# Eight windowed-attention layers of a four-part network: their phases in one program, with the norm and the network between two attention stretches laid out anew

**Trace summary.** One profiled execution on the slowest core, in us unless ns is written; L12 is line 12 of the kernel. 1 busy time (PEld: TensorE's weight loads), 2 busy tenths in 40 slices (PEclk: granted clock), 3 DMA queues, 4 the chain that ended last, 5 costly groups with the idle time before them and its releaser, 6 DMA issues. The chain is left out here.

```text
span 5461.5 us, 198836 instructions
## 1 busy us (share of the span) xinstructions
PE 4916.6 (90%) x79698; PEld 3224.2 (59%) x79698; DVE 3683.0 (67%) x5907; ACT 3530.5 (65%) x7836; POOL 2977.3 (55%) x3701
## 2 busy tenths in 40 slices
PE   3888879998999989998999899998999878798998
PEld 1333357774777557774777567764777534575675
DVE  2777758873887467864888378755877344793883
ACT  3566658873888558873888378864887333673673
POOL 0000058871888368863888188844887000781880
PEclk7899989998999999999999999999999988999998
DMA  2100021110111111111111011110111100110111
GB/s 88 37 26 25 8 67 39 40 38 25 38 39 39 31 31 39 39 31 31 40 39 40 27 34 40 39 39 23 39 39 38 38 1 27 38 35 19 31 35 39
DMA packets 166650, 192.40 MB, mean 35 GB/s; under 512 B 49711, under 2 KB 119244, under 8 KB 164172
## 3 DMA queue, kind: packets, MB, share of 16 engines
q1 hardware_dynamic: 165708, 179.41, 12.2%
HBM read 44.87 MB, written 8.39 MB: 10 GB/s over the span
## 5 line engine op out<-in xcount | busy, mean ns | idle before, releaser
L795 POOL TENSOR_TENSOR arena<-arena 128x1024 f32<-128x1024 f32 x384 | 904.8, 2356 | 17.6 <-DVE arena L729 5.3
L548 PE MATMUL psum<-arena 128*128 128x512 f32 x1536 | 768.5, 624 | 115.5 <-DVE arena L729 55.9
L801 POOL TENSOR_TENSOR arena<-arena,att_rinv 128x1024 f32<-128x1024 f32 x384 | 730.5, 1902 | 56.8 <-POOL arena L795 2.6
L713 ACT ACTIVATE arena<-psum 64x256 f32<-64x256 f32 x1536 | 581.2, 378 | 263.8 <-PE psum L626 248.7
L439 POOL TENSOR_TENSOR arena<-arena,att_scale_qk 128x352 f32<-128x352 f32 x80 | 71.1, 928 | 1228.6 <-PEq L2128 598.9
L737 DVE TENSOR_REDUCE att_ssq<-arena 128x16 f32<-128x1024 f32 x384 | 464.4, 1209 | 138.6 <-ACT arena L659 138.6
L755 DVE TENSOR_REDUCE att_den<-arena 128x8 f32<-128x512 f32 x384 | 263.5, 686 | 432.9 <-ACT arena L690 432.9
L635 PEld LDWEIGHTS psum<-arena 128*128 128x128 f32 x3072 | 410.5, 196 | 190.1 <-issue 175.1
L729 DVE TENSOR_TENSOR arena<-psum,arena 128x512 f32<-128x512 f32 x768 | 490.9, 681 | 0.0
L342 PE MATMUL psum<-hn,ffn_w 128*114 (+3 forms) x972 | 452.5, 617 | 32.4 <-ACT L360 32.4
L548 PEld LDWEIGHTS psum<-arena 128*128 128x128 f32 x1536 | 269.4, 195 | 358.2 <-issue 290.5
(11 more groups left out here) (206 smaller groups left out, 10316.6 us busy)
## 6 DMA issues: line engine op xcount, KB each, us to landing
arena<-arena SPq DMA_DIRECT2D x768, 64.0 KB, 2.0
arena<-arena SPq DMA_DIRECT2D x1536, 32.0 KB, 1.9
arena<-arena SPq DMA_DIRECT2D x128, 128.0 KB, 2.3
arena<-parts SPq DMA_DIRECT2D x384, 32.0 KB
arena<-in_L_wqkv SPq DMA_DIRECT2D x7, 1536.0 KB, 7.2
xres<-xa SPq DMA_DIRECT2D x32, 256.0 KB, 2.3
parts<-arena SPq DMA_DIRECT2D x16, 384.0 KB, 2.9
arena<-in_L_wo SPq DMA_DIRECT2D x7, 512.0 KB, 7.2
```

Of the source, the lines that this page charges most:

```text
L548: mm = nc.tensor.matmul(ps[:, side, :], s.h[:, tile % NT, :], att.wqkv[:, at:at + GW], start=True, stop=True, skip_group_check=True)
L713: ins = nc.scalar.activation(dst, src, ACT.Copy)
L795: nc.gpsimd.tensor_tensor(flat(s.qkr[:, n % 2, :, :]), flat(s.cos[:, :, :]), flat(s.sin[:, :, :]), ALU.add).then_inc(s.s_rotated, 1)
L801: nc.gpsimd.tensor_tensor(qk, qk, s.rinv[:, :].unsqueeze(2).to_broadcast([P, 2 * GH, HD]), ALU.mult).then_inc(s.s_normalised, 1)
```

**Starting point.**

| what | value |
|---|---|
| time, median of 3 runs | 5457.94 us (5451.3 to 5461.81) |
| the profiled execution, its own time | 5463.28 us |
| its span in the trace | 5461.5 us |
| mean granted TensorE clock | 0.947 |
| TensorE busy | 4916.6 us (90%) |
| VectorE, ScalarE, GpSimd busy | 3683.0 (67%), 3530.5 (65%), 2977.3 us (55%) |
| start of the first and of the last of the six attention phases (their table loads) | 732.2 and 3735.8 us |

**Computes.**

```python
for i in range(DEPTH):                                  # 6, then 2 in the last part
    x = attn_layer(shift_tokens(x), Wqkv[i], q_scale[i], k_scale[i], Wo[i]) + x
    x = ffn_layer(shift_tokens(x), ln_g[i], ln_b[i], W1[i], b1[i], W2[i], b2[i]) + x
# ffn_layer: layernorm, 128 -> 2 x 341, a * gelu(gate), 341 -> 128
```

**Change tried.** The layers of one part become one block without barriers or hardware loop: the code of all layers is written out, semaphores count on over the layers. The norm has two banks for turned chunks and one for chunks turned back (bank 2 in the six-layer part, 5 and then 2 in the two-layer part); its chunks stand between the last rounds of the attention units, and each waits for its own four tiles. The network works in 24 tiles (8 chunks by 3 column blocks), with one bank each for gate, value and down product and no surplus products; it begins before the last norm chunk is written. The first q and k product of the next layer stands at tile 19 of the network, its squares and sums at tile 21. The network phase of the third part uses the same new program in a block of its own.

```diff
+FFN_AT = ARENA - 5 * HALF
...
-            return m.psum[:, n % 4, :]
+            return m.psum[:, turned_banks[n], :]
-            return m.psum[:, 4 + n % 4, :]
+            return m.psum[:, back_banks[n], :]
...
+        def earlier(banks, n):
+            return max((i for i in range(n) if banks[i] == banks[n]), default=-CH * before - 1)
...
-            done(pe, s.s_un, n - 4)
+            if not within(n):
+                return
+            done(pe, s.s_un, earlier(turned_banks, n))
+            if banks_ready and n == 0:
+                banks_ready(pe)
+            if tile_ready:
+                tile_ready(pe, PER * n + PER - 1)
...
-            done(pe, s.s_out, n - 4)
+            done(pe, s.s_out, earlier(back_banks, n))
+            if back_ready and n == 0:
+                back_ready(pe)
...
+        def act_body(act, n):
+            act_guess(act, n + 1)
+            act_square(act, n + 2)
+            act_write(act, n - 1)
+        def dve_body(dve, n):
+            dve_newton(dve, n)
+            dve_sum(dve, n + 1)
+            dve_scale(dve, n)
...
-        avals, gates, down = m.psum[:, 0:3, :], m.psum[:, 3:6, :], m.psum[:, 6, :]
+        p_gate, p_value, p_down = m.psum[:, 5, :], m.psum[:, 6, :], m.psum[:, 7, :]
...
+        def pe_gate(pe, k):
+            if not 0 <= k < KS:
+                return
+            if chunk_ready and k % 3 == 0:
+                chunk_ready(pe, k // 3)
+            done(pe, s.s_gate, k - 1)
+            up(pe, p_gate, HID, k).then_inc(s.s_gp, 1)
+        def pe_value(pe, k):
+            if not 0 <= k < KS:
+                return
+            done(pe, s.s_u, k - 1)
+            up(pe, p_value, 0, k).then_inc(s.s_ap, 1)
+        def pe_down(pe, k):
+            if not 0 <= k < KS:
+                return
+            n, c = divmod(k, 3)
+            done(pe, s.s_u, k)
+            if c == 0:
+                done(pe, s.s_x, n - 1, KS // 3)
+            nc.tensor.matmul(p_down, s.w2[0:HC[c], c, :], s.u[0:HC[c], c, :], start=c == 0, stop=True,
+                             skip_group_check=True).then_inc(s.s_down, 1)
+        def pe_body(pe, k):
+            pe_gate(pe, k + 2)
+            pe_value(pe, k + 1)
+            pe_down(pe, k - 1)
...
+        def dve_body(dve, k):
+            dve_gated(dve, k)
+            if k % 3 == 1:
+                dve_add(dve, k // 3 - 1)
...
@@ class Banded
+            if begins(n):
+                att.loaded(pe, begins(n))
...
+                done(pe, ffn.s_x, ffn.TILES // 3 * begins(n) - 1)
...
+            if layer:
+                done(act, ffn.s_x, ffn.TILES // 3 * (layer - 1) + place // 4)
...
+        def early_steps_ended(eng, layer):
+            done(eng, s.s_rotated, (layer + 1) * UNITS - 1)
+            done(eng, s.s_v_copied, (layer + 1) * UNITS - 1)
...
+        def pe_early(pe, layer):
+            pe_qk(pe, layer * UNITS)
+        def dve_early(dve, layer):
+            dve_sums(dve, layer * UNITS)
+            dve_rope(dve, layer * UNITS)
+        def act_stage_early(act, layer):
+            act_stage(act, layer * UNITS)
+        def act_squares_early(act, layer):
+            act_squares(act, layer * UNITS)
+        def act_start(act, layer):
+            act_guess(act, layer * UNITS)
+            act_body(act, layer, -1)
...
@@ def windowed_family
-            with nc.Fori(0, L) as layer:
-                load_ffn = lambda sp: ffn.load(sp, *(t[pre + "_" + n][ds(layer, 1)][0] for n in ("w1", "w2", "vec")))
-                if G == Banded.G:
-                    band.phase(sp_work=load_ffn)
-                else:
-                    pair.phase(sp_work=load_ffn)
-                norm.phase("layer", terms=[(m.center_a, m.xb, False), (m.center_b, m.xb, True)], gain=ffn.vec[:, 0:1],
-                           bias=ffn.vec[:, 1:2], out=m.hn)
-                ffn.phase(m.xb, m.xa, ACT.Gelu, sp_work=load(layer + 1), pool_work=lambda pool: att.scale_tables(pool, loading=True))
+            run = (band if G == Banded.G else pair).program()
+            UNITS, CH, KS = run.units, norm.CH, ffn.TILES
+            def norm_of(layer):
+                return norm.program("layer", terms=[(m.center_a, m.xb, False), (m.center_b, m.xb, True)], gain=ffn.vec[:, 0:1],
+                                    bias=ffn.vec[:, 1:2], out=m.hn, before=layer, turned_banks=(0, 1) * 4, back_banks=run.free_banks,
+                                    banks_ready=lambda eng: run.early_steps_ended(eng, layer),
+                                    back_ready=lambda eng: run.back_bank_free(eng, layer),
+                                    tile_ready=lambda eng, tile: run.tile_added(eng, layer, tile),
+                                    gain_ready=lambda eng: ffn.loaded(eng, layer))
+            def ffn_of(layer):
+                return ffn.program(m.xb, m.xa, ACT.Gelu, before=layer, chunk_ready=lambda eng, n: eng.wait_ge(norm.s_out, CH * layer + n + 1))
+            with nc.Block() as block:
+                @block.sync
+                def _(sp):
+                    for layer in range(L):
+                        for u in range(UNITS):
+                            run.shift(sp, layer * UNITS + u)
+                            if u == 7:
+                                if layer:
+                                    sp.wait_ge(ffn.s_x, CH * layer)
+                                ffn.load(sp, *(t[pre + "_" + n][layer] for n in ("w1", "w2", "vec")))
+                        run.products_ended(sp, layer)
+                        if layer + 1 < L:
+                            att.load(sp, *(ap[layer + 1] for ap in family_arrays(pre)))
+                @block.tensor
+                def _(pe):
+                    run.pe_early(pe, 0)
+                    for layer in range(L):
+                        n, f = norm_of(layer), ffn_of(layer)
+                        for i in range(run.pe_first, UNITS):
+                            run.pe(pe, layer, i)
+                        n.pe_turn(pe, 0)
+                        n.pe_turn(pe, 1)
+                        for i in range(3):
+                            run.pe(pe, layer, UNITS + i)
+                            n.pe_turn(pe, 2 * i + 2)
+                            n.pe_back(pe, 2 * i)
+                            if i < 2:
+                                n.pe_turn(pe, 2 * i + 3)
+                                n.pe_back(pe, 2 * i + 1)
+                        run.pe(pe, layer, UNITS + 3)
+                        n.pe_turn(pe, 7)
+                        n.pe_back(pe, 5)
+                        n.pe_back(pe, 6)
+                        for k in range(-2, KS + 1):
+                            f.pe_body(pe, k)
+                            if k == 0:
+                                n.pe_back(pe, 7)
+                            if layer + 1 < L and k == 19:
+                                run.pe_early(pe, layer + 1)
+                @block.scalar
+                def _(act):
+                    act.preload_act_table_set("natural_log_exp_and_others")
+                    run.act_stage_early(act, 0)
+                    run.act_squares_early(act, 0)
+                    run.act_start(act, 0)
+                    for layer in range(L):
+                        n, f = norm_of(layer), ffn_of(layer)
+                        for i in range(run.act_first, UNITS):
+                            run.act(act, layer, i)
+                        for c in range(-2, 2):
+                            n.act_body(act, c)
+                        run.act(act, layer, UNITS)
+                        for c in range(2, 4):
+                            n.act_body(act, c)
+                        run.act(act, layer, UNITS + 1)
+                        for c in range(4, CH):
+                            n.act_body(act, c)
+                        act.preload_act_table(ACT.Gelu)
+                        for k in range(KS):
+                            f.act_gate(act, k)
+                            if k == 1:
+                                n.act_write(act, 7)
+                            if layer + 1 < L and k == 17:
+                                run.act_stage_early(act, layer + 1)
+                            if layer + 1 < L and k == 21:
+                                run.act_squares_early(act, layer + 1)
+                        if layer + 1 < L:
+                            act.preload_act_table_set("natural_log_exp_and_others")
+                            run.act_start(act, layer + 1)
+                @block.vector
+                def _(dve):
+                    run.dve_early(dve, 0)
+                    for layer in range(L):
+                        n, f = norm_of(layer), ffn_of(layer)
+                        for i in range(run.dve_first, UNITS):
+                            run.dve(dve, layer, i)
+                        for c in range(-1, 2):
+                            n.dve_body(dve, c)
+                        run.dve(dve, layer, UNITS)
+                        for c in range(2, 4):
```

(130 more changed lines are left out.)

462 lines of the change are left out of this document (235 added, 227 removed).

**Forecast.** TensorE was taken to bound norm and network. Six inner boundaries at 28.7 us (172 us), 16 us for each of the two last layers and about 5 for the third part's network sum to 209 us: 5250 us, range 5195 to 5320.

**After the run.** The kernel now needs 0.62% less time.

The changed kernel takes 5424.04 us, median of 5 runs (5420.16 to 5432.15), beside 5457.97 us for the kernel before; the ratio is 0.9938, 95% interval 0.9924 to 0.9951. Of the 209 us that were forecast, 34 came. Its span in the trace is 5423.3 us, 38.2 us shorter than before.

A forecast was written before the change was run, and what follows sets the result against it.

The forecast's parts named there:

- Last rounds and norm: Last value copy to first gelu: dependent steps fit beside 35 us of TensorE work, 13.6 us saved.
- the dependent steps fit beside it: Last value copy to first gelu: other engines' steps hide beside TensorE's 35 us, down from 48.6 us.
- The network: First gelu to last add: TensorE-bound, single banks cost nothing, three surplus gate products go, 2.6 us saved.
- The restart: Last add to next layer's first guess: 15.1 us shrink to about 2.5, 12.5 us saved per inner boundary.
- The feared way to the other side: Network's 216 tiles lose 0.5 us each, norm gains nothing, 75 us kept at layer starts: about 5490 us; slower 0.03.

**Why the prediction was wrong.**

The main cause of the small gain: the norm, given two PSUM banks for turned chunks and one for chunks turned back, ran as a serial chain through all engines, and the last attention rounds, laid between its chunks, lengthened that chain where they were to fill its waits. From the last value copy to the first gelu the changed kernel takes 58.0 us a layer, 9.5 more than before. With the norm put back behind the rounds and given four banks of each kind, and the rest of the change kept but for the waits at the start of norm and network, the stretch takes 44.3 us and the kernel 5301.56 us, 122 us less than the changed kernel. By the traces 108 us of these lie in the eight stretches, and most of the rest in the networks, whose first add comes 14.6 us behind the first gelu instead of 16.4.

Point by point:

- **Last rounds and norm: 13.6 us saved in each of eight layers. Wrong, and the step that failed.** The prediction added TensorE's busy time of both parts, 35 us, and said that "the dependent steps fit beside it". They did not: the stretch grew by 9.5 us in the six-layer part and by 6.0 and 3.5 us in the two layers of the last part, +66 us where -109 were forecast. That difference of 175 us is as large as the distance from 5250 to 5424, but only because two other errors cancel by luck: the restarts saved 47 us more than forecast, and the networks took 27 us more where 21 less were forecast. The failed step is a busy time taken for a duration. TensorE was busy 36.8 of the 48.6 us before already; what sets the length is how far the dependent engines may run ahead of each other, and the change took exactly that away.
- **What made the chain.** There are two rings, both closed once for each chunk. Through the turned banks: scaling of chunk n frees the bank for the product of n+2; its square and its sum follow; and the scaling of n+1 stands behind that sum on VectorE. Through the one bank for chunks turned back: the write of a chunk frees it for the next transposes back, the next product stands behind these on TensorE, its square follows, and the next write stands behind that square on ScalarE. Each takes 4.06 us with TensorE at its higher clock level and up to 5.6 us at the lower. The runs bear out both: a third turned bank alone gave 63 us over six layers, a second bank for the chunks turned back alone 42 us, scaling ahead of the sum alone 31 us over eight. They do not add up (third bank and order together: 67 us). The Trainium skill, page "PSUM — Partial Sum Buffer", section "Summary: rules for kernel authors", asks for a different bank (or at least a different quadrant) where PSUM is read while matmuls run, guarded by semaphores. The kernel keeps to this by its semaphores, and the trace shows the price with two banks: one product of the norm started only behind the scaling that read its bank, after 2.98 us idle. No run here leaves the guard out.
- **Banks against place.** With the few banks kept and the chunks behind the rounds the stretch takes 54.7 us and the kernel 5405.85 us. So, in this order, 10.4 of the 13.7 us between 58.0 and 44.3 are the banks', and 3.3 the interleaving's, which costs where it was to save: squares of the norm stand 11.5 to 12.5 us and 7.5 us apart where an attention round lies between them. Part of these 3.3 us is the clock, and how much was not measured: the granted clock is 0.84 over the interleaved stretch, where behind idle times of 5.3 and 3.0 us the pairs of products go from 0.39 to 0.63 us, and 0.91 with the few banks behind the rounds, where the same rings run at 0.39. The banks' part is not the clock's: with four banks of each kind it is 0.88.
- **The network: bound by TensorE, one bank of each kind costs nothing, 2.6 us saved. Right for the steady part, wrong at the ends.** The adds stand 7.73 us apart before and 7.74 after. But at the start products wait 1.21 and 1.54 us for gelus, one of which stands behind the write of the last norm chunk, and the first add comes 16.4 us behind the first gelu instead of 11.2. At the end the last add comes 3.9 us sooner than its distance of 7.7, more than the 2.6 of the surplus products. At the inner boundaries the early q and k product (1.7 us) lies inside the stretch, and the early rope work on VectorE holds an eviction for 1.5 us. The network takes 69.6 us instead of 65.2, and 64.8 us in the last of the six layers, which has no early work and whose first add comes after 14.6 us.
- **The restart: 12.5 us saved at six boundaries. Right in kind, too small.** It gave 20.7 us at each boundary of the six-layer part and 18.3 in the two-layer part. The forecast left 2.5 us between the last add and the next guess; as table load, squares and sums all moved ahead of the last add, the guess now comes 4.9 us before it. About 3.2 us of it come back as early work inside the network, and 0.5 us in the attention behind it (471.2 us before, 471.7 after, second to sixth layer). This is where the measured gain comes from.
- **The feared way to the other side** was 0.5 us lost in each network tile by single banks and stalls of the written-out code, with no gain at the norm, "whose two banks bind it". The first half did not come: the adds of the steady part keep their distance, and the attention stretches of the second to sixth layer are 0.5 us longer on the mean. The second half did, and worse: it was priced as no gain, and it was a loss of 66 us. Slower than before had been given a chance of 0.03 only; what kept the kernel faster are the restarts.

The sum by these terms: six boundaries' restarts -122, rounds and norm +66, network +27, the third part with its surroundings and the first layer's start -10, together -39 us; the attention stretches add 1, and the spans differ by 38.2.

What stays open: whether interleaving pays with room enough. With the third turned bank and the scaling moved ahead of the sum it still took 50.7 us against 44.3 behind the rounds. In the six-layer part the last rounds use the other four banks, so four of each kind cannot be had between them, and an order in which the transposes back never wait was not tried.

**What to carry to other kernels.**

Before laying two stages into each other, count what the merged order leaves of buffers, not only the busy time of the fullest engine: write down for one chunk which step frees the buffer that the step n+2 needs, and follow it through each engine's order; if the path comes back to the next chunk's step, its length is the time per chunk (here 4.06 to 5.6 us, against 1.70 to 3.6 with four banks of each kind). There can be more than one such path: here a second one, through the single bank for chunks turned back, was equally long. A busy share of 76% in the stretch already says that at a like clock about a quarter is to be had by overlap at most. Removing a restart, by contrast, gave more than forecast, and it needs only a few instructions moved ahead of the boundary.

**What the runs showed of the hardware.**

GpSimd and VectorE get in each other's way for small operations too. In the kernel with the norm behind the rounds, the rope tables are scaled on GpSimd (eight operations of 0.93 us from 1237.91 us) while the norm runs. VectorE's timeline there:

```profile
1237.74 0.16 DVE L257 SCALAR_TENSOR_TENSOR arena<-arena 128x4 f32<-128x4 f32 x1
1237.93 0.92 DVE L260 SCALAR_TENSOR_TENSOR arena<-arena 128x4 f32<-128x4 f32 x1
1238.77 0.67 DVE L243 TENSOR_REDUCE arena<-arena 128x4 f32<-128x512 f32 x1
1239.37 0.67 DVE L268 TENSOR_TENSOR arena<-psum,arena 128x512 f32<-128x512 f32 x1
1239.96 0.66 DVE L253 SCALAR_TENSOR_TENSOR arena<-arena 128x4 f32<-128x4 f32 x1
1240.66 0.86 DVE L257 SCALAR_TENSOR_TENSOR arena<-arena 128x4 f32<-128x4 f32 x1
1241.55 0.85 DVE L260 SCALAR_TENSOR_TENSOR arena<-arena 128x4 f32<-128x4 f32 x1
```

An operation on four elements per partition takes 0.16 us alone and 0.66 to 0.92 us beside it, at most one GpSimd operation long; the sum (one input) and the scaling (one input in PSUM) keep their 0.67 us. By this two sums in the norm are 3.56 us apart during the table scaling. The Trainium skill, page "SBUF — State Buffer", section "Who interferes with whom", says that the port pair which VectorE and GpSimd share is an exclusive lock, that a VectorE instruction with two SBUF inputs contends with a GpSimd instruction that reads SBUF, and that one with at most one SBUF input does not; the trace agrees in all three kinds of instruction, 0.66 to 0.92 us instead of 0.16 for the first and an unchanged 0.67 us for the other two.
